# MoE router turned round: x moves, the centroids stand; logits turned back by small fp32 matmuls

## The chip, the cores and the metric

The kernel runs on one core of a Trainium2 chip. The metric is the device time of one launch in microseconds, the median of several runs.

## The reference, cut to what matters

Six stages work in turn on a residual stream of 4 batches x 512 tokens x 256 features: FFN, attention, FFN, MoE, attention, MoE, each on normalised rows. The change touches the MoE stages alone, whose core is

```python
scores = jax.nn.sigmoid(flat @ centroids.T) + bias      # 16 routed experts
vals, idx = jax.lax.top_k(scores, 4)
gating = zeros.at[rows, idx].set(vals)
gating = gating / jnp.clip(gating.sum(-1, keepdims=True), 1e-08)
# out = flat + shared experts(flat) + sum over experts of relu(flat @ w1 + b1) @ w2 * gate
```

The reference is in fp32. Because the top 4 depend on small differences of logits, the kernel works with two parts of each operand, a high one rounded to the reduced type fp32r and a low one that holds the rest.

## The kernel before, in words

**Layout.** `XH` and `XL` hold the high and low part of the normalised x, turned so that the features lie on the partitions: two feature halves f, each 128 x 512 tokens, for the current and the next batch. `W` holds both parts of the expert weights, stacked into 25 tiles of 128 hidden rows (3 of shared, 22 of routed experts; one routed expert has 176 rows, so tiles straddle experts). `CT` holds both parts of the centroids.

**A batch of the MoE phase** runs over the 25 tiles k. On TensorE, `up(k)` makes the hidden rows of tile k (6 matmuls of 512 columns, `three_passes` at L212 to L214, into one of 3 PSUM banks), and `down(k - 4)` multiplies an earlier tile back (4 pairs, L221 and L222, into banks 4 to 7, where they add up over the whole batch). Between them a tile passes through ScalarE (relu, L865, out of PSUM into `HR`), VectorE (times the gates of its experts, L984, into `HF`), ScalarE (`hi`, high part, L878, three tiles behind relu) and POOL (low part, L907). Every engine works through its own list in program order; a wait holds back all that stands behind it on that engine.

**The router** of a batch is made ahead of need. In the first batch of a phase (b = 0) it comes right after `up(0)`; for batch b + 1 it comes in batch b after `up(17)` and ahead of `down(13)`. It takes 24 matmuls (L1015): for each of 4 groups of 128 tokens, two feature halves and three products of parts (high x high, low x high, high x low), with a 128 x 128 piece of x as the stationary operand and 16 columns of centroids moving. They leave tokens on the partitions and 16 logits for each group in PSUM bank 0. ScalarE takes the sigmoid (L847; in its list at k = 1 or, for the next batch, after relu of tile 16), VectorE adds the bias, finds the best four (L935 to L941) and makes the gates (L955 to L965). TensorE transposes the gates (L1022, after `up(3)` in the first batch, after `up(22)` for the next one), ScalarE copies them out (L852, L853), SP writes one copy to memory (L819) and reads each expert's row back, spread over the partitions (L824, `GB`), where VectorE's L984 needs it.

PSUM bank 0 is shared by the logits, the transposed gates and the transposes of the next batch's normalised x (L186, at k = 12 and 14). In the first batch of the second MoE phase, the weight tiles from the ninth on are still to be split into parts by ScalarE and VectorE (L548, L553).

Of the kernel before, what the change touches and what calls it, by code (L numbers as in the profile page):

```python
# [15 lines left out]
F32 = mybir.dt.float32  # L16
# [7 lines left out]
P = 128  # L24
BATCHES = 4
SEQ = 512
# [75 lines left out]
def kernel_program(nc, t, out):  # L102

    with ExitStack() as top:
# [3 lines left out]
        def sem(name):  # L108
            return top.enter_context(nc.semaphore(name))
# [107 lines left out]
        def down_product(pe, h_hi, h_lo, w, first, stop, done):  # L217
# [11 lines left out]
            "rest_zero", "rest_rows", "rest_lo", "gate", "up", "silu", "h", "hh", "hl", "h_used")}  # L229
        ms = {n: sem("m_" + n) for n in tuple(f"raw{k}" for k in range(len(RAW_GROUPS))) + (  # L230
            "w_hi", "w_lo", "const", "zero", "ct_hi", "ct_lo",
            "b2_hi", "b2_lo", "logits", "scores", "gate_steps", "g2", "gt", "gt_ready", "gf", "gd", "gb0", "gb1", "gb2", "gb3",
            "hid", "relu", "h", "hh", "hl", "h_used", "xn_added")}
        a0 = {n: sem("a0_" + n) for n in ATT_SEMS}
        a1 = {n: sem("a1_" + n) for n in ATT_SEMS}


        def start_sync(sp):
# [264 lines left out]
        class MoeWeights:  # L503


            def __init__(self, ctx, phase, occ, ready):
                self.occ, self.ready = occ, ready
                self.ctx, self.phase = ctx, phase

                def right(name, shape, dt=F32):  # L510
                    return ctx.enter_context(nc.sbuf_tensor(f"{name}_{phase}", shape, dt, side="right"))

                self.b1 = right("B1", [P, MT])
                self.b2r = right("B2R", [P, D])
                self.b2 = right("B2", [P, 2, D], F32R)
                self.cr = right("CR", [P, DH, NR])
                self.ct = right("CT", [P, 2, DH, NR], F32R)
                self.rb = right("RB", [P, NR])

                tile = 2 * (DH * P + D)  # L520
                offset = nc.sbuf_top - 4 * tile * MT
                self.w = nc.alloc_sbuf_tensor_at(f"W_{phase}", [P, MT, 2, DH * P + D], F32R, offset=offset)
                self.raw = nc.alloc_sbuf_tensor_at(f"RAW_{phase}", [P, MT, 2, DH * P + D], F32, offset=offset)
                right("EARLY", [P, tile * ready])
                self.right = right
# [38 lines left out]
            def consts_hi(self, act, n):  # L564
                if n == 0:
                    act.wait_ge(ms["const"], 4 * 16 * (self.occ + 1))
                    act.activation(self.ct[:, 0, :, :], self.cr[:], ACT.Copy).then_inc(ms["ct_hi"], 1)
                else:
                    act.activation(self.b2[:, 0, :], self.b2r[:], ACT.Copy).then_inc(ms["b2_hi"], 1)

            def consts_lo(self, dve, n):
                if n == 0:
                    dve.wait_ge(ms["ct_hi"], self.occ + 1)
                    dve.tensor_tensor(self.ct[:, 1, :, :], self.cr[:], self.ct[:, 0, :, :].bitcast(F32),
                                      ALU.subtract).then_inc(ms["ct_lo"], 1)
                else:
                    dve.wait_ge(ms["b2_hi"], self.occ + 1)
                    dve.tensor_tensor(self.b2[:, 1, :], self.b2r[:], self.b2[:, 0, :].bitcast(F32),
                                      ALU.subtract).then_inc(ms["b2_lo"], 1)
# [186 lines left out]
        def moe_phase(phase, occ, e0, mw, att=None):  # L766
# [4 lines left out]
            with ExitStack() as ctx:  # L771
                def mb(name, shape, dt=F32):
                    return sb(ctx, f"{name}_{phase}", shape, dt)

                W, B1, B2, CT, RB = mw.w, mw.b1, mw.b2, mw.ct, mw.rb
                AHEAD = 3
                SC = mb("SC", [P, TT, NR + 8])
                V8 = mb("V8", [P, TT, 8])
                MR = mb("MR", [P, TT, NR + 8])
                GK = mb("GK", [P, TT, NR])  # L780
# [61 lines left out]
                @block.scalar  # L842
                def _(act):

                    def router(r):
                        act.wait_ge(ms["logits"], r + 1)
                        act.activation(SC[:, :, 0:NR], PS[:, 0, 0:TT * NR].rearrange("p (j n) -> p j n", j=TT),  # L847
                                       ACT.Sigmoid).then_inc(ms["scores"], 1)

                    def gates_in(r):  # L850
                        act.wait_ge(ms["gt"], r + 1)
                        act.activation(GF[GROW:GROW + NR, r % 2, :], PS[GROW:GROW + NR, 0, :], ACT.Copy).then_inc(ms["gf"], 1)  # L852
                        act.activation(GT[:, r % 2, :], PS[:, 0, :], ACT.Copy).then_inc(ms["gt_ready"], 1)  # L853

                    for b, par, s, e, g in STEPS:
                        def relu(k):
                            m, w = MORDER[k], MW[MORDER[k]]
                            act.wait_ge(ms["hid"], s * MT + k + 1)
                            if k < HRN:
                                act.wait_ge(ms["h"], ONE + s * RT)  # L860
                            elif k - HRN < ST:
                                act.wait_ge(ms["hl"], ONE + s * MT + k - HRN + 1)
                            else:
                                act.wait_ge(ms["h"], ONE + s * RT + k - HRN - ST + 1)
                            act.activation(HR[0:w, k % HRN, :], PS[0:w, 1 + k % BANKS, :], ACT.Relu,  # L865
                                           bias=B1[0:w, m:m + 1]).then_inc(ms["relu"], 1)

                        def hi(k):
                            m, w = MORDER[k], MW[MORDER[k]]
                            if m >= RT:  # L870
                                act.wait_ge(ms["relu"], ONE + s * MT + k + 1)
                            else:
                                act.wait_ge(ms["h"], ONE + s * RT + k - ST + 1)
                            if k >= 2:
                                act.wait_ge(ms["h_used"], ring(s, MT - 1, k, 2))
                            else:
                                act.wait_ge(y_done, ONE + e * DH)
                            act.activation(HH[0:w, k % 2, :], h_tile(k), ACT.Copy).then_inc(ms["hh"], 1)  # L878

                        for k in range(MT):  # L880
                            if b == 0 and mw.ready <= k + AHEAD < MT:
                                mw.split_hi(act, k + AHEAD)
                            if b == 2 and att and k % 4 == 2 and k // 4 < att.PIECES:
                                att.split_hi(act, k // 4)
                            if k == 1 and b == 0:
                                router(s)
                            if k >= HI_LAG:
                                hi(k - HI_LAG)
                            relu(k)
                            if k == ST and b == 0:  # L890
                                gates_in(s)
                            if k in (13, 15) and g < LAST:
                                ln_hi_one(act, g + 1, 1 - par, k // 2 - 6, 0)
                            if k == 16 and b < BATCHES - 1:
                                router(s + 1)
                            if k == 21 and b < BATCHES - 1:
                                gates_in(s + 1)
                        for k in range(MT - HI_LAG, MT):
                            hi(k)
# [15 lines left out]
                def _(dve):  # L915
# [2 lines left out]
                                   (G2[:, :, 2 * NR:2 * NR + NS].bitcast(F32), 1.0)):  # L918
                        dve.memset(dst, v).then_inc(ms["zero"], 1)
                    dve.wait_ge(ms["const"], CONST * (occ + 1))  # L920
                    dve.wait_ge(ms["zero"], 3 * occ + 3)

                    def best_scores(r):

# [80 lines left out]
                @block.tensor  # L1005
                def _(pe):
                    for b, par, s, e, g in STEPS:
                        def router(r, par):

                            for j in range(TT):  # L1010
                                tok = slice(j * P, (j + 1) * P)
                                for f in range(DH):
                                    dst = PS[:, 0, j * NR:(j + 1) * NR]
                                    for n, (x_, c_) in enumerate(((XH, 0), (XL, 0), (XH, 1))):
                                        mm = pe.matmul(dst, x_[:, par, f, tok], CT[:, c_, f, :],  # L1015
                                                       start=f == 0 and n == 0, stop=f == DH - 1 and n == 2)
                            mm.then_inc(ms["logits"], 1)

                        def gates_transposed(r):
# [25 lines left out]
                        for k in range(MT):  # L1045
# [11 lines left out]
                            if k == 17 and b < BATCHES - 1:  # L1057
                                pe.wait_ge(xl_ready, (g + 1) * DH + DH)
                                router(s + 1, 1 - par)
                            if k == 22 and b < BATCHES - 1:  # L1060
                                gates_transposed(s + 1)
                            if k == LAG:
# [681 lines left out]
```

## Time and profile before

| what | value |
|---|---|
| time, median of 3 runs | 1395.75 us (1394.91 to 1403.49) |
| the profiled execution | 1395.27 us, span 1393.5 us |
| TensorE busy | 1298.4 us, 93% of the span |
| TensorE weight loads | 1000.4 us, 72%, beside the matmuls |
| VectorE, ScalarE, POOL busy | 59%, 45%, 36% |
| mean granted TensorE clock | 0.972 |

A matmul's time runs from its start to a modelled end and overlaps the next one's, so the pace of TensorE is read from the distance of starts, not from durations. The granted clock is a share of full speed, with two levels in this run: 1.00 is 2.4 GHz and 0.50 is 1.2 GHz. The MoE phases run from about 503 to 820 us and from about 1072 us to the end.

### The profile page before, as it was taken

The numbers are of one execution on the slowest core, as the hardware profiler recorded it, in microseconds if no ns is written. First come the engines' busy times: TensorE is split into PE (matmuls) and PEld (weight loads), VectorE is DVE, ScalarE is ACT, GpSimd is POOL, SyncE is SP. The second block draws the span as 40 slices with busy tenths as digits, with TensorE's granted clock in tenths as the row PEclk, the third lists the DMA queues.
The fourth block names the chain that finished last, engine by engine and source line by source line (L and its number), as shares of the span: only waits on it lengthen the run. The fifth ranks groups of instructions, "written<-read, shape, count | busy, mean of one in ns | idle before, by whom it ended". The sixth has DMA issues, their size and how long they took to land. (4 is left out here: it accounts for less than half of the span.)

```text
span 1393.5 us, 20739 instructions
## 1 busy us (share of the span) xinstructions
PE 1298.4 (93%) x7312; PEld 1000.4 (72%) x7312; DVE 817.7 (59%) x2243; ACT 626.8 (45%) x1111; POOL 497.3 (36%) x478
## 2 busy tenths in 40 slices
PE   7999889999979999999999988999997999999998
PEld 4688666666557878888787865666665787878786
DVE  8856588888536735443443349878873664333422
ACT  3443245545624444454444423545554654444443
POOL 0243423323013324453434453153300534344344
PEclk9999989999989999999999998999999999999999
DMA  7200354344050003323221213211201522222223
GB/s 187 59 0 1 51 67 70 51 66 70 2 187 8 1 9 121 113 75 82 69 80 61 97 42 89 63 41 30 47 13 64 160 75 75 77 67 79 69 90 107
DMA packets 57303, 94.58 MB, mean 68 GB/s; under 512 B 13328, under 2 KB 18320, under 8 KB 57008
## 3 DMA queue, kind: packets, MB, share of 16 engines
q1 hardware_dynamic: 51792, 84.03, 21.8%
q0 software_dynamic: 5120, 9.12, 4.1%
q8 instruction: 58, 0.95, 0.3%
q14 instruction: 45, 0.37, 0.1%
q10 hardware_dynamic: 288, 0.11, 0.0%
HBM read 70.54 MB, written 2.36 MB: 52 GB/s over the span
## 5 line engine op out<-in xcount | busy, mean ns | idle before, releaser
L984 DVE TENSOR_TENSOR HFM<-HR,GB 128x512 f32<-128x512 f32 x176 | 139.0, 794 | 332.5 <-ACT HR L865 165.3
L907 POOL TENSOR_TENSOR HLM<-HFM,HHM 128x512 fp32r<-128x512 f32 x176 | 234.5, 1334 | 276.9 <-ACT HHM L878 275.9
L221 PE MATMUL PS<-W,HHM 128*128 128x512 f32 (+1 forms) x800 | 299.0, 407 | 11.3 <-POOL HLM L907 11.3
L1376 ACT ACTIVATE PT<-PS 128x512 f32<-128x512 f32 (+1 forms) x352 | 177.5, 557 | 174.9 <-PE PS L1591 138.1
L1448 DVE CUSTOM_DVE_ANT_0 PS<-PS,MKB 128x128 f32<-128x128 f32 (+3 forms) x512 | 234.0, 522 | 19.1 <-PE PS L1557 18.7
L222 PE MATMUL PS<-W,HLM 128*128 128x256 f32 (+1 forms) x800 | 227.8, 285 | 0.0
L865 ACT ACTIVATE HR<-PS,B 128x512 f32<-128x512 f32 (+1 forms) x200 | 137.6, 688 | 157.9 <-PE PS L214 157.9
L221 PEld LDWEIGHTS PS<-W,HHM 128*128 128x128 f32 (+1 forms) x800 | 153.1, 191 | 57.8 <-POOL HLM L907 21.3
L878 ACT ACTIVATE HHM<-HFM 128x512 fp32r<-128x512 f32 x176 | 111.2, 632 | 139.3 <-PE PS L222 96.1
L212 PE MATMUL PS<-XH,W 128*128 128x512 f32 (+1 forms) x400 | 161.3, 403 | 5.5 <-PEq L583 3.2
L214 PE MATMUL PS<-XL,W 128*128 128x512 f32 (+1 forms) x400 | 160.7, 402 | 0.0
L213 PE MATMUL PS<-XH,W 128*128 128x512 f32 (+1 forms) x400 | 160.1, 400 | 0.0
L222 PEld LDWEIGHTS PS<-W,HLM 128*128 128x128 f32 (+1 forms) x800 | 153.8, 192 | 5.6
L1579 PE MATMUL PS<-QZ,KS 128*128 128x512 f32 (+2 forms) x384 | 134.3, 410 | 15.6 <-ACT PT L1376 10.5
L1557 PE MATMUL PS<-KS,QZ 126*128 126x128 f32 (+3 forms) x512 | 127.3, 363 | 13.0 <-DVE NM L1448 9.7
L1579 PEld LDWEIGHTS PS<-QZ,KS 128*128 128x128 f32 x384 | 68.8, 191 | 45.1 <-ACT PT L1376 35.9
L1557 PEld LDWEIGHTS PS<-KS,QZ 126*128 126x128 f32 x512 | 74.5, 200 | 30.6 <-issue 14.9
L212 PEld LDWEIGHTS PS<-XH,W 128*128 128x128 f32 (+1 forms) x400 | 76.9, 192 | 24.0 <-issue 5.1
L751 POOL TENSOR_TENSOR HL<-HF,HH 128x512 fp32r<-128x512 f32 x40 | 53.4, 1336 | 106.8 <-ACT HH L697 106.8
L214 PEld LDWEIGHTS PS<-XL,W 128*128 128x128 f32 (+1 forms) x400 | 76.2, 190 | 18.8
L213 PEld LDWEIGHTS PS<-XH,W 128*128 128x128 f32 (+1 forms) x400 | 76.5, 191 | 11.5 <-issue 0.2
L1607 PE MATMUL PS<-PT,V 128*32 128x512 f32 (+3 forms) x1024 | 75.5, 436 | 5.2 <-ACT PT L1376 5.2
(150 smaller groups left out, 2176.0 us busy)
## 6 DMA issues: line engine op xcount, KB each, us to landing
GB<-gates SPq DMA_DIRECT2D x64, 256.0 KB, 3.2
RAW<-in_m_w SPq DMA_DIRECT2D x50, 256.0 KB, 5.8
QZ<-QKH SPq DMA_DIRECT2D x128, 64.0 KB, 2.3
GB<-gates SPq DMA_DIRECT2D x32, 224.0 KB, 2.9
GB<-gates SPq DMA_DIRECT2D x32, 192.0 KB, 2.8
KS<-QKH POOLq DMA_DIRECT2D x80, 64.0 KB, 3.6
GB<-gates SPq DMA_DIRECT2D x32, 160.0 KB, 2.5
QZ<-QKL SPq DMA_DIRECT2D x64, 64.0 KB, 3.6
```

What stands on the lines that cost most here:

```text
L212: pe.matmul(psum, w_hi, x_hi, start=start, stop=False)
L213: pe.matmul(psum, w_lo, x_hi, start=False, stop=False)
L214: return pe.matmul(psum, w_hi, x_lo, start=False, stop=stop)
L221: pe.matmul(PS[:, 4 + j, :].rearrange("p (a n) -> p a n", a=2), h_hi[:, tok], w, start=first, stop=False)
L222: mm = pe.matmul(PS[:, 4 + j, 0:D], h_lo[:, tok], w[:, 0, :], start=False, stop=stop)
L865: act.activation(HR[0:w, k % HRN, :], PS[0:w, 1 + k % BANKS, :], ACT.Relu, bias=B1[0:w, m:m + 1]).then_inc(ms["relu"], 1)
L907: pool.tensor_tensor(HL[0:w, k % 2, :], h_tile(k), HH[0:w, k % 2, :].bitcast(F32), ALU.subtract).then_inc(ms["hl"], 1)
L984: dve.tensor_tensor(HF[:, k % 2, :], HR[:, k % HRN, :], GB[:, n % NG, :], ALU.mult).then_inc(ms["h"], 1)
L1376: act.activation(PT[:, m % RING, 0:w], PS[:, st_bank(m), 0:w], ACT.Exp, scale=0.25).then_inc(A["exp"], 1)
L1448: dve.tensor_tensor_reduce(out=src, in0=src, in1=MKB[:, SEQ - n:], scale=-1.0, scalar=-2.0 * PAD, op0=ALU.add, op1=ALU.min, accum_out=NM[: ...
L1557: mm = pe.matmul(PS[:, b0 + h, c0:c0 + n], QZ[0:MAXROW, z, qt * P:(qt + 1) * P], KS[0:MAXROW, kidx(a, z), 0:n], start=True, stop=True)
L1579: pe.matmul(dst, KS[:, kidx(a, z), kt * P:(kt + 1) * P], QZ[:, z + heads[0]:z + heads[-1] + 1, kt * P:SEQ], start=True, stop=False)
```

## The change

The router's product is turned round. Both parts of the centroids, 32 columns, are the stationary operand, and x moves: for each feature half, first XH and then XL, 512 tokens at once, 4 matmuls that add up in 32 rows of PSUM bank 0 (rows 0 to 15 against the high centroids, 16 to 31 against the low ones; low x times low centroids, left out before, is now in the sum). ScalarE copies these 32 x 512 values into `LT`. Then 4 fp32 matmuls with a 32 x 128 piece of `LT` stationary and the 32 x 16 matrix `PAIR` (two identities on top of each other) moving add both halves and turn the tokens back onto the partitions. The sigmoid and all behind it read the same place as before. The new sum stands one tile later than the product on TensorE, and the sigmoid for the next batch one tile later on ScalarE. `CT` is laid out so that both parts of one feature half lie side by side. Three semaphores that nothing waited for in their phase are no longer made.

```diff
--- before.py
+++ after.py
@@ -229,10 +229,10 @@
             "rest_zero", "rest_rows", "rest_lo", "gate", "up", "silu", "h", "hh", "hl", "h_used")}
         ms = {n: sem("m_" + n) for n in tuple(f"raw{k}" for k in range(len(RAW_GROUPS))) + (
             "w_hi", "w_lo", "const", "zero", "ct_hi", "ct_lo",
-            "b2_hi", "b2_lo", "logits", "scores", "gate_steps", "g2", "gt", "gt_ready", "gf", "gd", "gb0", "gb1", "gb2", "gb3",
+            "b2_hi", "b2_lo", "logits_t", "logits_in", "logits", "scores", "gate_steps", "g2", "gt", "gt_ready", "gf", "gd", "gb0", "gb1", "gb2", "gb3",
             "hid", "relu", "h", "hh", "hl", "h_used", "xn_added")}
-        a0 = {n: sem("a0_" + n) for n in ATT_SEMS}
-        a1 = {n: sem("a1_" + n) for n in ATT_SEMS}
+        a0 = {n: sem("a0_" + n) for n in ATT_SEMS if n not in ("rope", "sum")}
+        a1 = {n: sem("a1_" + n) for n in ATT_SEMS if n != "bias"}
 
 
         def start_sync(sp):
@@ -514,7 +514,7 @@
                 self.b2r = right("B2R", [P, D])
                 self.b2 = right("B2", [P, 2, D], F32R)
                 self.cr = right("CR", [P, DH, NR])
-                self.ct = right("CT", [P, 2, DH, NR], F32R)
+                self.ct = right("CT", [P, DH, 2, NR], F32R)
                 self.rb = right("RB", [P, NR])
 
                 tile = 2 * (DH * P + D)
@@ -564,14 +564,14 @@
             def consts_hi(self, act, n):
                 if n == 0:
                     act.wait_ge(ms["const"], 4 * 16 * (self.occ + 1))
-                    act.activation(self.ct[:, 0, :, :], self.cr[:], ACT.Copy).then_inc(ms["ct_hi"], 1)
+                    act.activation(self.ct[:, :, 0, :], self.cr[:], ACT.Copy).then_inc(ms["ct_hi"], 1)
                 else:
                     act.activation(self.b2[:, 0, :], self.b2r[:], ACT.Copy).then_inc(ms["b2_hi"], 1)
 
             def consts_lo(self, dve, n):
                 if n == 0:
                     dve.wait_ge(ms["ct_hi"], self.occ + 1)
-                    dve.tensor_tensor(self.ct[:, 1, :, :], self.cr[:], self.ct[:, 0, :, :].bitcast(F32),
+                    dve.tensor_tensor(self.ct[:, :, 1, :], self.cr[:], self.ct[:, :, 0, :].bitcast(F32),
                                       ALU.subtract).then_inc(ms["ct_lo"], 1)
                 else:
                     dve.wait_ge(ms["b2_hi"], self.occ + 1)
@@ -775,6 +775,8 @@
                 W, B1, B2, CT, RB = mw.w, mw.b1, mw.b2, mw.ct, mw.rb
                 AHEAD = 3
                 SC = mb("SC", [P, TT, NR + 8])
+                LT = mb("LT", [2 * NR, SEQ])
+                PAIR = mb("PAIR", [2 * NR, NR])
                 V8 = mb("V8", [P, TT, 8])
                 MR = mb("MR", [P, TT, NR + 8])
                 GK = mb("GK", [P, TT, NR])
@@ -842,6 +844,10 @@
                 @block.scalar
                 def _(act):
 
+                    def logits_in(r):
+                        act.wait_ge(ms["logits_t"], r + 1)
+                        act.activation(LT[:], PS[0:2 * NR, 0, :], ACT.Copy).then_inc(ms["logits_in"], 1)
+
                     def router(r):
                         act.wait_ge(ms["logits"], r + 1)
                         act.activation(SC[:, :, 0:NR], PS[:, 0, 0:TT * NR].rearrange("p (j n) -> p j n", j=TT),
@@ -882,6 +888,8 @@
                                 mw.split_hi(act, k + AHEAD)
                             if b == 2 and att and k % 4 == 2 and k // 4 < att.PIECES:
                                 att.split_hi(act, k // 4)
+                            if k == 0 and b == 0:
+                                logits_in(s)
                             if k == 1 and b == 0:
                                 router(s)
                             if k >= HI_LAG:
@@ -892,6 +900,8 @@
                             if k in (13, 15) and g < LAST:
                                 ln_hi_one(act, g + 1, 1 - par, k // 2 - 6, 0)
                             if k == 16 and b < BATCHES - 1:
+                                logits_in(s + 1)
+                            if k == 17 and b < BATCHES - 1:
                                 router(s + 1)
                             if k == 21 and b < BATCHES - 1:
                                 gates_in(s + 1)
@@ -918,7 +928,8 @@
                                    (G2[:, :, 2 * NR:2 * NR + NS].bitcast(F32), 1.0)):
                         dve.memset(dst, v).then_inc(ms["zero"], 1)
                     dve.wait_ge(ms["const"], CONST * (occ + 1))
-                    dve.wait_ge(ms["zero"], 3 * occ + 3)
+                    dve.wait_ge(ms["zero"], 4 * occ + 3)
+                    dve.tensor_tensor(PAIR[:], IDENT[0:2 * NR, 0:NR], IDENT[0:2 * NR, NR:2 * NR], ALU.add).then_inc(ms["zero"], 1)
 
                     def best_scores(r):
 
@@ -1005,15 +1016,21 @@
                 @block.tensor
                 def _(pe):
                     for b, par, s, e, g in STEPS:
+
                         def router(r, par):
 
+                            for f in range(DH):
+                                for x_ in (XH, XL):
+                                    mm = pe.matmul(PS[0:2 * NR, 0, :], CT[:, f, :, :], x_[:, par, f, :], start=f == 0 and x_ is XH,
+                                                   stop=f == DH - 1 and x_ is XL)
+                            mm.then_inc(ms["logits_t"], 1)
+
+
+                        def router_sum(r):
+                            pe.wait_ge(ms["logits_in"], r + 1)
+                            pe.wait_ge(ms["zero"], 4 * occ + 4)
                             for j in range(TT):
-                                tok = slice(j * P, (j + 1) * P)
-                                for f in range(DH):
-                                    dst = PS[:, 0, j * NR:(j + 1) * NR]
-                                    for n, (x_, c_) in enumerate(((XH, 0), (XL, 0), (XH, 1))):
-                                        mm = pe.matmul(dst, x_[:, par, f, tok], CT[:, c_, f, :],
-                                                       start=f == 0 and n == 0, stop=f == DH - 1 and n == 2)
+                                mm = pe.matmul(PS[:, 0, j * NR:(j + 1) * NR], LT[:, j * P:(j + 1) * P], PAIR[:], start=True, stop=True)
                             mm.then_inc(ms["logits"], 1)
 
                         def gates_transposed(r):
@@ -1057,6 +1074,10 @@
                             if k == 17 and b < BATCHES - 1:
                                 pe.wait_ge(xl_ready, (g + 1) * DH + DH)
                                 router(s + 1, 1 - par)
+                            if k == 18 and b < BATCHES - 1:
+                                router_sum(s + 1)
+                            if k == 1 and b == 0:
+                                router_sum(s)
                             if k == 22 and b < BATCHES - 1:
                                 gates_transposed(s + 1)
                             if k == LAG:
```

## Rows read from the trace of the kernel before

**Rows 1.** The page: busy times of the engines; the granted clock in 40 slices.
```profile
PE 1298.4 (93%) x7312; PEld 1000.4 (72%) x7312; DVE 817.7 (59%) x2243; ACT 626.8 (45%) x1111; POOL 497.3 (36%) x478
...
PEclk9999989999989999999999998999999999999999
```

**Rows 2.** The waits, whole run: who waited for whom, us, times, longest.
```profile
PE PS L221 <- POOL HLM L907: 11.3, 16, 1.5
```

**Rows 3.** The instructions of line 1015 (ns min/median/max), and who waited for them.
```profile
L1015 PE MATMUL PS<-CT,XH x128: 172/256/361, 506.4 to 1284.6; 128*128 128x16 f32 x128
...
  ACT SC L847: 30.3, 8
```

**Rows 4.** Timeline of TensorE inside a later router: start us, us, instruction.
```profile
634.27 0.26 PE L1015 MATMUL PS<-CT,XL 128*128 128x16 f32 x1
...
634.61 0.26 PE L1015 MATMUL PS<-CT,XL 128*128 128x16 f32 x1
```

**Rows 5.** The chain of waits around the last router: start us, us, what.
```profile
1281.38 0.23 PE PS L214
...
1282.32 2.58 PE PS L1015 x24
1284.90 0.33 PE PS L221
1285.44 0.43 PE PS L221
...
1288.88 0.23 PE PS L213
```

**Rows 6.** Stretches: us, busy of PE, PEld, DVE, ACT, POOL, granted clock, DMA, GB/s.
```profile
505.00:517.00 12.00, 12.00 (x57) 9.79 (x56) 3.30 (x23) 5.82 (x9) 1.29 (x1) 0.78 0.00 0
524.00:530.00 6.00, 4.57 (x22) 3.48 (x22) 4.45 (x8) 3.03 (x6) 3.29 (x3) 1.00 0.49 154
618.00:628.00 10.00, 10.00 (x56) 8.46 (x55) 4.11 (x6) 4.95 (x8) 5.83 (x6) 1.00 0.49 101
633.00:641.00 8.00, 8.00 (x44) 7.17 (x43) 0.83 (x2) 1.95 (x4) 1.47 (x2) 0.79 0.09 35
1073.00:1085.00 12.00, 12.00 (x62) 9.90 (x62) 3.29 (x23) 6.44 (x11) 1.28 (x1) 0.86 1.00 350
```

**Rows 7.** Timeline of TensorE: the transposes of the gates and the next matmul.
```profile
652.47 0.60 PE L1022 MATMUL PS<-IDENT,G 128*128 128x128 f32 x4
652.83 0.48 PE L221 MATMUL PS<-W,HHM 128*128 128x512 f32 x1
```

**Rows 8.** Timeline, first batch of the first MoE phase.
```profile
506.37 0.21 PE L1015 MATMUL PS<-CT,XH 128*128 128x16 f32 x1
...
506.61 0.69 ACT L865 ACTIVATE HR<-PS,B 128x512 f32<-128x512 f32 x1 [7.47 <-PE PS L214]
...
507.31 1.28 ACT L847 ACT_TABLE_LOAD   x1
...
509.39 0.22 ACT L847 ACTIVATE SC<-PS 128x64 f32<-128x64 f32 x1 [0.79 <-PE PS L1015]
...
513.26 0.23 DVE L965 TENSOR_TENSOR G<-GK,G 128x64 fp32r<-128x64 f32 x1
...
515.02 0.60 PE L1022 MATMUL PS<-IDENT,G 128*128 128x128 f32 x4
...
515.93 0.59 ACT L852 ACTIVATE GF<-PS 16x512 f32<-16x512 f32 x1
```

**Rows 9.** Timeline, first batch of the second MoE phase.
```profile
1073.99 0.17 PE L1015 MATMUL PS<-CT,XH 128*128 128x16 f32 x1
...
1076.76 0.22 ACT L847 ACTIVATE SC<-PS 128x64 f32<-128x64 f32 x1 [0.59 <-PE PS L1015]
...
1082.40 0.60 PE L1022 MATMUL PS<-IDENT,G 128*128 128x128 f32 x4
```

**Rows 10.** Timeline of POOL behind a later router.
```profile
638.10 1.28 POOL L907 TENSOR_TENSOR HLM<-HFM,HHM 128x512 fp32r<-128x512 f32 x1 [5.79 <-ACT HHM L878]
```

## The prediction, made before the changed kernel was run

> **What bounds the kernel now.** I read the page first. TensorE is busy 93% of the span and its clock line is not at full everywhere [rows 1]. The list of waits says how much TensorE lacks in the MoE phases: its only repeated wait there is for POOL's low halves, 11.3 us in 16 places of the whole run [rows 2]. So inside a MoE batch TensorE sets the pace, and time taken off its stream is time off the span, unless something else becomes late. The router's line then shows what is to be won: 128 of its 192 matmuls have this form (the other 64 take XL), each turning only 16 columns against a fresh 128x128 weight load, and ScalarE waits for them in all 8 routers, 30.3 us together [rows 3].
>
> The timeline gives the pace: three router matmuls pass in 0.34 us (634.27 to 634.61), 0.112 us each, so the load of the weights and not the 16 columns sets it [rows 4]. 24 of them are 2.69 us at full clock. The chain of waits holds them whole in the batches after the first of a phase, 2.58 us up to the last one's end [rows 5]. It shows a second cost behind them: the matmuls of 512 columns ahead of the router follow each other by 0.235 us (1281.38 to 1282.32 is four of them), those behind it by 0.43, and by 1288.88 at 0.23 again [rows 5]. The stretches say the same: around this router the granted clock is 0.79 over 8 us with TensorE busy for all 8.00, while a stretch of the same work with eight small transposes in it has 1.00, and so has one in which TensorE stood still for 1.43 of 6 us [rows 6]. The level is 1.2 GHz behind the router and 2.4 ahead. All six routers outside first batches have 0.79 over such 8 us (one row stands for them). 0.21 x 8 = 1.68 us is what the low clock costs each time; TensorE wasn't idle before it, it only did sparse work. In the two first batches the clock is also low behind the router (0.78 and 0.86 over 12 us, the former with the start at 1.2 GHz in it) [rows 6].
>
> **The change, part by part.**
>
> *Removed:* 24 router matmuls, 2.69 us of TensorE each time (24 x 0.112).
>
> *Added, the product:* 4 matmuls of 512 moving columns, 4 x 0.235 = 0.94 us [rows 5]. Their stationary side is 32 columns wide instead of 128; no row has that for this type, and I take no gain from it.
>
> *Added, the sum:* 4 fp32 matmuls, stationary 32 rows x 128 columns, 16 columns moving. The trace before has no true fp32 product. The nearest rows: the four fp32 transposes take 0.36 us (652.47 to 652.83) [rows 7], which is the lower bound; the router's own matmul with its load takes 0.112 [rows 4]. If each fp32 product is worked off as two such load and matmul pairs, the sum is 4 x 2 x 0.112 = 0.90 us; as four pairs 1.79 us. I take 0.90, between the ends, since the 16 columns are cheap and only the loads count, and keep 0.36 and 1.79 for the range. The Trainium skill (FP8 and Floating Point Precision, TensorE Precision Notes) says that true fp32 takes four passes through the array; if each pass had its own load, that is the 1.79 us end, and the sum of the savings would be 5.3 us smaller. No row of this trace shows it.
>
> *Added, the copy:* one ScalarE copy of 32x512 out of PSUM; the copy of 16x512 at 515.93 takes 0.59 us [rows 8]. In a later batch ScalarE waited about 5 us at the sigmoid for the old router, and now waits once for the product and once for the sum. With T the start of the product: product done T+0.94, copy to T+1.6, hi(14) to T+2.3, and POOL's 1.3 us [rows 10] to T+3.7. TensorE does down(13) and up(18) (1.40 us each, six intervals of 0.235) by T+3.7, the sum to T+4.6 and only then needs the low half of tile 14. So both new waits are covered: the copy by down(13) and up(18), about 2 us of cover. What is queued behind ScalarE's second wait (sigmoid after the sum) is hi(15), done near T+5.6, its low half near T+7.0; down(15) comes at T+7.4. That cover is thin, 0.4 us. If it failed, TensorE would wait some tenths in each of 6 batches. VectorE's best scores come after its product of tile 17, which waits for the low half of tile 15 at T+7.0, later than the sigmoid; the transposes of the gates are four tiles later. SP and its gate rows follow the transposes and see only an earlier start.
>
> *PAIR* (one small VectorE add a phase) lies in VectorE's wait for the scores. The weights' new order in CT and the three dropped semaphores cost nothing: same instructions and sizes.
>
> *The clock.* The sparse stretch shrinks from 2.69 us to one of about 0.9 us, and it stands apart from the product by 2.8 us of dense work. Short sparse stretches (transposes, 0.36 us) and even the 1.43 us of standstill left the clock at full [rows 6, 7]. I expect the drops behind the router to go: 1.68 us each.
>
> *Later batches, 6 of them:* 2.69 - 0.94 - 0.90 + 1.68 = 2.53 us each, **15.2 us**.
>
> *First batches, 2 of them.* Here the router's answer is needed three tiles later, and the path goes through ScalarE and VectorE. In the first MoE phase the product starts at 506.37; its result can be copied from about 507.5, to 508.1; relu of tile 0 (0.69) waits behind that, to 508.8; then the table load of 1.28 us, to 510.1, against a sigmoid at 509.39 now. From sigmoid to the last gate operation are 4.10 us (509.39 to 513.49) [rows 8], so the gates are ready at 514.2. TensorE would be through up(3) at 506.37 + 0.94 + 1.40 + 0.90 + 2.80 = 512.4 and waits some 1.8 us, a new wait. The transposes start at 514.2 instead of 515.02: 0.8 us. By the same lengths in the second MoE phase: product at 1073.99, sigmoid at 1077.7 instead of 1076.76, gates at 1081.8, transposes instead of 1082.40: 0.6 us [rows 9]. What follows there (gate rows by DMA, POOL's wait) hangs on the transposes, so the gain passes through: **1.4 us**. The clock that is won back in a first batch is swallowed by that wait.
>
> Sum: 15.2 + 1.4 = 16.6 us. The profiled execution took 1395.27 us with a span of 1393.5; the median of the runs is 0.5 us above it. 1395.3 - 16.6 = **1378.7 us**, 1.2% less. A mean granted clock near 0.98, from 0.972, belongs to it.
>
> **The rivals.**
>
> *The sum costs four pairs each, clock kept.* 1.79 us instead of 0.90, 5.3 us in six batches, and a tenth in first batches: 1384 us. For it: no row shows a true fp32 product, and the value taken is a choice between ends; against: nothing in the trace. 0.20.
>
> *The clock still falls behind each router,* because the sum is sparse and the product fills only 32 of the 128 columns of the array. Six times 1.68 us come back: 1378.7 + 10.1 = 1388.8 us. For it: the sparse work at 112 ns a matmul made it fall; against: it is a third as long. The Trainium skill (TensorE: Matmul & The Clock Gate, Part 1) says the gate goes by how busy the engine has recently been; by this page alone sparse but gapless work should not have cost the clock, and by it the drops would have another cause and stay, which gives this rival's time; rows 6 speak against that, as the busy engine fell and the one with a gap did not. 0.13.
>
> *Slower: the sum is dear.* Its place is TensorE's stream behind up(18), with down(14) and the sigmoid behind it; sixteen pairs of load and matmul at the pace of the low clock (0.112 x 0.43 / 0.235 = 0.205 us) are 3.3 us. Then a router has 0.94 + 3.3 against 2.69, with the clock falling as before: +1.55 us in six batches, 9.3 us. In the first batches the sigmoid waits for the sum, to about 512.2 and 1079.8, and the transposes come 1.3 and 1.5 us later than now: 1395.3 + 9.3 + 2.8 = 1407.4 us. The point from which it decides: with the clock falling, a sum above 2.69 - 0.94 = 1.75 us; with the clock kept, above 3.4 us. For it: the clock did fall behind sparse work; against: a row of small fp32 transposes passes at under 0.1 us each [rows 7]. 0.06.
>
> *The new wait of hi(15) is not covered* by 0.4 us, or the first batches give nothing: at most 0.5 us x 6 and 1.4: 1383 us. 0.06.
>
> **How the numbers follow.** Forecast 0.55, its own range 1375.5 (sum at 0.36 us: 6 x 0.54 = 3.2 less) to 1381.5; the rivals 0.20, 0.13, 0.06, 0.06. 8 in 10 is held by 1374 to 1390: the lower end adds a little for a narrow stationary side, the upper takes in the four pairs and the clock that stays low. Over or under 1% is 1381.8 and 1409.7, about what can be told from no change. Faster by over 1%: the forecast and a third of the first and last rival, 0.64; within 1% 0.33, with half of the slower rival, whose 1407.4 us is 0.9% over; slower 0.03.
>
> **What would show it.** Right: eight groups of four 512-column router matmuls 0.235 us apart; the four sums within 0.4 to 1.8 us; 0.43 us intervals gone behind the later routers and 1.00 granted there; a TensorE wait of 1 to 2 us ahead of the transposes of the two first batches, ended by VectorE; the sigmoid in later batches about T+4.6. Wrong: low clock behind product or sum; a TensorE wait for POOL at down(14) or down(15); sums over 2 us.

## The result and the profile after

The changed kernel took 1392.1 us in the median against 1398.16 us for the kernel before in the same comparison (7 runs each); the ratio is 0.9944, with a 95% interval of 0.9926 to 0.9962. It is faster, by 0.56% or about 8 us, where 16.6 us were forecast and the range ended at 1390. The ratio is that of the means (1391.1 and 1399.0 us); the medians are 6.1 us apart. A repetition with more runs gave 0.9957 (0.9942 to 0.9973). The median of the kernel before was 1395.75 us on the runs known at the time of the prediction and 1398.2 with four more: single executions of either kernel spread over 7 to 9 us. The ratios here leave out slow executions, of which there was one, of pad_tiles (1607.63 us).

The page of the profiled execution, 1390.63 us with a span of 1388.8 (busy times of the engines; granted clock in 40 slices; against [rows 1]):

```profile
PE 1287.3 (93%) x7216; PEld 983.6 (71%) x7216; DVE 822.4 (59%) x2245; ACT 630.1 (45%) x1119; POOL 503.3 (36%) x478
...
PEclk9999999999989999999999998999999999999999
```

The instructions by the tiles CT and LT (ns min/median/max), in place of [rows 3]:

```profile
L1024 PE MATMUL PS<-XH,CT x16: 388/392/628, 507.0 to 1279.5; 128*32 128x512 f32 x16
L1024 PE MATMUL PS<-XL,CT x16: 390/395/628, 507.4 to 1279.7; 128*32 128x512 f32 x16
...
L1033 PE MATMUL PS<-PAIR,LT x64: 257/258/278, 510.3 to 1283.6; 32*128 32x16 f32 x64
L849 ACT ACTIVATE LT<-PS x8: 587/588/588, 509.0 to 1280.1; 32x512 f32<-32x512 f32 x8
```

The change does what it says: 32 products and 8 copies in 8 routers. The 64 instructions of the sum are 8 a router, so each of its four fp32 matmuls is two pairs of load and matmul, as taken in the prediction. The timeline of a later batch gives their places (start us, us, instruction):

```profile
632.25 0.39 PE L1024 MATMUL PS<-XH,CT 128*32 128x512 f32 x1
...
633.17 0.40 PE L221 MATMUL PS<-W,HHM 128*128 128x512 f32 x1
633.37 0.59 ACT L849 ACTIVATE LT<-PS 32x512 f32<-32x512 f32 x1 [3.03 <-PE PS L1024]
...
634.55 1.29 POOL L917 TENSOR_TENSOR HLM<-HFM,HHM 128x512 fp32r<-128x512 f32 x1 [4.25 <-ACT HHM L884]
...
636.06 1.06 PE L1033 MATMUL PS<-PAIR,LT 32*128 32x16 f32 x8
637.05 0.50 PE L221 MATMUL PS<-W,HHM 128*128 128x512 f32 x1
637.16 0.23 ACT L853 ACTIVATE SC<-PS 128x64 f32<-128x64 f32 x1 [2.11 <-PE PS L1033]
...
637.98 1.30 POOL L917 TENSOR_TENSOR HLM<-HFM,HHM 128x512 fp32r<-128x512 f32 x1 [2.14 <-ACT HHM L884]
```

The product takes 633.17 - 632.25 = 0.92 us, the sum 637.05 - 636.06 = 0.99 us, and the matmuls behind either follow at the pace of 2.4 GHz. TensorE waits for nothing: down(14) starts at 637.05 and its low half was done at 635.84; down(15) started at 639.94, and its low half was done at 639.28.

**A ledger by marks.** The place where the rest of the gain went is found by comparing the starts of three marks on TensorE in every batch: the first router matmul, the first transpose of the gates (L1022, L1039 after), the first product with B2 at the batch's end (L1071, L1092). The distances are worked out from the timelines, in us; "clean" are the five later routers other than the one made in the first batch of the second MoE phase, where TensorE can also come to wait for split weights.

| stretch | before | changed |
|---|---|---|
| router to gates, clean later batches | 18.19 to 18.23 | 16.03 to 16.04 |
| router to gates, first later router of the second MoE phase | 18.21 | 17.52 |
| gates to B2, same batch | 13.28 to 13.29 | 13.86 to 13.88 |
| B2 to the next router | 46.99, 47.00 | 46.79 to 46.82 |
| B2 to B2, fourth batch (no router) | 73.20, 72.35 | 73.60, 72.72 |
| router to gates, first batches | 8.65, 8.41 | 9.32, 8.47 |
| gates to next router, first batches | 40.73, 42.77 | 39.20, 44.45 |
| B2 of the fourth batch to the next phase's router | 256.5 | 258.7 |

Behind the routers of the changed kernel the clock stays at full, as in this stretch from router to gates (us, busy of PE, PEld, DVE, ACT, POOL, granted clock, DMA share, GB/s):

```profile
632.20:648.30 16.10, 16.10 (x84) 13.12 (x83) 9.13 (x28) 6.97 (x12) 6.93 (x5) 1.00 0.21 66
```

So in this pair of executions the router's own stretch gains 2.19 us, near the 2.53 forecast. But 0.4 us are given back in every batch, even the fourth, in which no router stands; the first batches give nothing; and the first line of the ledger for before, as the next run shows, is that of one execution and not of the kernel.

### The profile page after: what moved, and what is told of

The parts are those of the page before. It is cut to its first block and busy times, and to the rows that moved or that the text cites. A ratio compares the mean times of both kernels' runs of the same rounds, so it can differ in the third digit from the quotient of the medians.

```text
span 1388.8 us, 20565 instructions
## 1 busy us (share of the span) xinstructions
PE 1287.3 (93%) x7216; PEld 983.6 (71%) x7216; DVE 822.4 (59%) x2245; ACT 630.1 (45%) x1119; POOL 503.3 (36%) x478
## 5 line engine op out<-in xcount | busy, mean ns | idle before, releaser
L917 POOL TENSOR_TENSOR HLM<-HFM,HHM 128x512 fp32r<-128x512 f32 x176 | 241.1, 1371 | 258.4 <-ACT HHM L884 257.2
L995 DVE TENSOR_TENSOR HFM<-HR,GB 128x512 f32<-128x512 f32 x176 | 132.9, 761 | 307.9 <-ACT HR L871 154.2
L221 PE MATMUL PS<-W,HHM 128*128 128x512 f32 (+1 forms) x800 | 295.4, 403 | 13.0 <-POOL HLM L917 13.0
L222 PE MATMUL PS<-W,HLM 128*128 128x256 f32 (+1 forms) x800 | 224.4, 280 | 0.0
L212 PE MATMUL PS<-XH,W 128*128 128x512 f32 (+1 forms) x400 | 159.2, 398 | 5.6 <-PEq L583 3.2
L213 PE MATMUL PS<-XH,W 128*128 128x512 f32 (+1 forms) x400 | 158.5, 396 | 0.0
L212 PEld LDWEIGHTS PS<-XH,W 128*128 128x128 f32 (+1 forms) x400 | 75.1, 188 | 25.6 <-issue 5.3
L213 PEld LDWEIGHTS PS<-XH,W 128*128 128x128 f32 (+1 forms) x400 | 75.2, 188 | 10.9
```

The lines of the kernel that those rows point to most:

```text
L212: pe.matmul(psum, w_hi, x_hi, start=start, stop=False)
L213: pe.matmul(psum, w_lo, x_hi, start=False, stop=False)
L221: pe.matmul(PS[:, 4 + j, :].rearrange("p (a n) -> p a n", a=2), h_hi[:, tok], w, start=first, stop=False)
L222: mm = pe.matmul(PS[:, 4 + j, 0:D], h_lo[:, tok], w[:, 0, :], start=False, stop=stop)
L917: pool.tensor_tensor(HL[0:w, k % 2, :], h_tile(k), HH[0:w, k % 2, :].bitcast(F32), ALU.subtract).then_inc(ms["hl"], 1)
L995: dve.tensor_tensor(HF[:, k % 2, :], HR[:, k % HRN, :], GB[:, n % NG, :], ALU.mult).then_inc(ms["h"], 1)
```

## The experiments

**The kernel before, again (before_again).** No edit.

> The kernel before, unchanged, for a second profile. Both theories: ratio 1.000 within 0.003. In its trace the stretch from the router to the transposed gates is 18.2 us in the later batches and from there to the B2 product 13.28 us, as in the first profile, if these are fixed by the program; the attention phases may differ by 1 to 2 us, if the granted clock there is a matter of the moment.

Measured: 0.999 (0.9974 to 1.0006), so no change, as it should be. But the first line of the ledger does not repeat: router to gates is 16.66, 19.80, 16.66, 16.67 and 18.20 us in the clean batches. Stretches of this trace, from router to gates:

```profile
553.60:570.30 16.70, 16.70 (x96) 14.42 (x95) 7.25 (x28) 6.62 (x11) 7.04 (x5) 1.00 0.27 81
630.50:650.40 19.90, 19.90 (x96) 17.01 (x96) 7.25 (x28) 6.61 (x11) 6.47 (x5) 0.83 0.19 67
710.60:727.30 16.70, 16.70 (x96) 14.40 (x95) 7.24 (x28) 6.61 (x11) 7.04 (x5) 1.00 0.26 81
...
1201.20:1217.90 16.70, 16.70 (x96) 14.43 (x95) 7.25 (x28) 6.61 (x11) 7.05 (x5) 1.00 0.24 80
1278.10:1296.40 18.30, 18.30 (x96) 15.65 (x95) 7.25 (x28) 6.61 (x11) 6.48 (x5) 0.91 0.23 74
```

Same program, same 96 matmuls, TensorE busy throughout: behind three of five routers the clock stayed at 2.4 GHz, behind one it was low for twice as long. A drop costs 1.53 to 1.57 us (18.19 to 18.23, less 16.66). The first profile, from which the prediction was made, happened to have one behind every router [rows 6]. The Trainium skill (TensorE: Matmul & The Clock Gate, Part 1) says that the monitor runs free of the kernel, so the point where the clock turns varies from run to run; these two traces agree, with 2 of 5 in one execution and 5 of 5 in the other.

**The changed kernel, again (after_again).** No edit.

> The changed kernel, unchanged. If the +0.59 us at the batch ends (13.87 against 13.28 us from gates to B2 product) and the 0.9 and 2.2 us lost around the second attention phase are properties of the kernel, they stand in this trace too and the ratio is 0.994 to 0.995. If they were chance of one execution, the batch ends or the attention phase are back at the values of before and the ratio may be 0.990 to 0.993.

Measured: 0.9957 (0.9942 to 0.9973). Router to gates is 16.03 or 16.04 us in all five clean batches again, gates to B2 is 13.85 or 13.86 us, and the first-batch gates stand at 8.79 and 8.47 us. So the longer batch ends belong to the kernel and not to one execution, though not to each batch: the fourth one of the first MoE phase took 72.84 us here, against 73.60 in the first trace and 73.20 before. The stretch over the attention phase is 262.1 us here against 258.7 and 256.5: that is no property of the kernel, it moves by several us from one execution to the next.

**The old router in four groups (split_old).** Of the kernel before, in the later batches:

```diff
+def router(r, par, js=range(TT)):  # only the token groups in js
 if k == 17 and b < BATCHES - 1:
-    router(s + 1, 1 - par)
+    router(s + 1, 1 - par, (0,))
+if k == 18 and b < BATCHES - 1:
+    router(s + 1, 1 - par, (2,))
 if k >= LAG:
     down(k - LAG)
+if k in (17, 18) and b < BATCHES - 1:
+    router(s + 1, 1 - par, (2 * (k - 17) + 1,))
```

The semaphore for ScalarE is signalled behind the last group alone, and ScalarE's sigmoid stands at k = 18 instead of 16.

> The old router matmuls, all 24, but in four groups of 6 with dense work (down 13, up 18, down 14) between them, sigmoid two tiles later; first batches as before. Theory A (the low clock behind the router comes from one sparse stretch of 2.7 us): the granted clock stays at 1.00 in later batches and each of the 6 is 1.3 to 1.6 us shorter, 8 to 9.5 us in all, ratio about 0.994, nothing of the arithmetic changed. Rival (any sparse work of this amount costs the clock, or the gain of the change came from the fewer matmuls): ratio 0.999 to 1.001 and 0.79 granted behind the router as before.

Measured: 0.9952 (0.9932 to 0.9971), 1391.18 us in the median: as much as the changed kernel gains, with all 192 old matmuls in place. Two groups and a stretch of this trace:

```profile
635.59 0.17 PE L1015 MATMUL PS<-CT,XH 128*128 128x16 f32 x1
...
636.17 0.48 PE L221 MATMUL PS<-W,HHM 128*128 128x512 f32 x1
...
637.66 0.17 PE L1015 MATMUL PS<-CT,XH 128*128 128x16 f32 x1
...
638.24 0.48 PE L212 MATMUL PS<-XH,W 128*128 128x512 f32 x1
```

```profile
635.60:652.30 16.70, 16.70 (x96) 14.43 (x95) 7.36 (x28) 6.08 (x10) 6.03 (x5) 1.00 0.31 80
```

All five clean stretches have 16.66 or 16.67 us, the value of the batches without a drop in before_again, and 1.00 granted. So the low clock comes from the sparse work in one piece, and it goes when the same work is cut up. It also shows what the arithmetic of the change is worth without the clock: 16.66 - 16.03 = 0.63 us a router.

**The sum twice (sum_twice).** Of the changed kernel:

```diff
-for j in range(TT):
+for j in list(range(TT)) * 2:
     mm = pe.matmul(PS[:, 0, j * NR:(j + 1) * NR], LT[:, j * P:(j + 1) * P], PAIR[:], ...)
```

> The changed kernel with each router sum done twice, the second writing the same again. If the sum costs what it takes on TensorE (0.99 us), the way from router to gates is 17.0 us instead of 16.03 in later batches, +6 us and another 1 us in the first ones. If a sparse stretch of 2 us is long enough to bring the low clock back, some of the 6 are 18 us or more.

Measured: 1.0017 (0.9994 to 1.0041), so the gain is gone. Two of five clean batches have 16.93 us, three have 18.48 to 18.55:

```profile
634.50:653.00 18.50, 18.50 (x92) 15.24 (x91) 7.47 (x28) 6.96 (x12) 6.49 (x5) 0.91 0.22 73
713.60:730.60 17.00, 17.00 (x92) 14.03 (x91) 9.16 (x28) 6.97 (x12) 6.93 (x5) 1.00 0.20 63
```

```profile
638.28 1.95 PE L1033 MATMUL PS<-PAIR,LT 32*128 32x16 f32 x16
640.16 0.60 PE L221 MATMUL PS<-W,HHM 128*128 128x512 f32 x1
...
640.77 0.63 PE L221 MATMUL PS<-W,HHM 128*128 128x512 f32 x1
641.20 0.41 PE L222 MATMUL PS<-W,HLM 128*128 128x256 f32 x1
...
642.70 0.63 PE L212 MATMUL PS<-XH,W 128*128 128x512 f32 x1
```

The second sum costs 16.93 - 16.03 = 0.90 us, and behind a sparse piece of 1.9 us the pairs of down(14) again take 0.64 us instead of 0.35: the drop is back in three of five, at 1.55 to 1.62 us each. That is the prediction's slower rival in small: a dear sum would have lost by its length and by the clock.

**The new router in later batches only (later_only).** The old 24 matmuls and the old order in the first batch of each phase, the change in the others (the first batch's calls of logits_in and router_sum taken out).

> New router in the later batches, the old one in both first batches of a phase. Theory A (the first batches give nothing, since the copy, the later sum and VectorE against POOL hold the gates up there): faster than the changed kernel by 0.5 to 2 us, ratio to before about 0.993. Rival (the first batches do give the 1.4 us forecast): slower than the changed kernel by 1 to 2 us, ratio about 0.9955.

Measured: 0.9939 (0.9922 to 0.9955) against 0.9957 (0.9942 to 0.9973) for the changed kernel in the same comparison. The intervals overlap; it leans to theory A, by which the first batches give nothing, but doesn't decide it. In its trace the gates of the two first batches stand 11.34 and 8.43 us behind the router. What the first batches are worth is read better from the traces of the changed kernel, below.

**Where the tiles lie (pad_tiles, after_last, lt_there, pair_there).** The regular 0.59 us at batch ends came even without a router in the batch, so I looked for what else the change altered, which is the place of the tiles in SBUF. pad_tiles is the kernel before with the two new tiles made and never used:

```diff
 SC = mb("SC", [P, TT, NR + 8])
+LT = mb("LT", [2 * NR, SEQ])
+PAIR = mb("PAIR", [2 * NR, NR])
 V8 = mb("V8", [P, TT, 8])
```

> The kernel before with the two new SBUF tiles, LT and PAIR, made at their place and never used. Theory P (the 0.59 us longer way from the gates' transposes to the B2 product, and 0.2 back behind it, come from where the hidden tiles lie in SBUF, which shifts the race of VectorE and POOL at a batch's end): 13.87 us there in all batches, 72.7 instead of 72.35 us for the fourth. Rival (they come from the work that the change moves): 13.28 and 72.35 as before. Time 0.998 to 1.002 of before.

after_last is the changed kernel with both lines moved behind the hidden tiles (below `HL = mb("HLM", ...)`), lt_there with only PAIR moved, pair_there with only LT moved.

> The changed kernel with LT and PAIR made behind the hidden tiles, so that all others lie where they lay before. Theory P: 13.28 us from gates to B2 product, 0.4 us less in each of 8 batches, 3 us in all, ratio about 0.992. Rival: 13.87 as in the changed kernel, ratio 0.995.

> The changed kernel with LT (2 KB a partition) at its place ahead of the hidden tiles and PAIR (64 bytes) behind them. If a shift of 2 KB is enough to turn the order of POOL and VectorE at the batch ends: 13.87 us from gates to B2 product, ratio 0.995. If the 64 bytes do it: 13.28 us and 0.992.

> The changed kernel with PAIR (64 bytes a partition) at its place ahead of the hidden tiles and LT behind them. If the 64 bytes, which take the hidden tiles off a multiple of 2 KB against where they were, turn the order: 13.87 us, ratio 0.995. If it needs the 2 KB: 13.28 us and 0.992.

| kernel | gates to B2, clean batches | fourth batch of the second MoE phase | ratio |
|---|---|---|---|
| before, before_again | 13.28 to 13.29 | 72.35 | |
| pad_tiles | 13.84 to 13.86 in four, 13.28 in one | 72.72 | 1.0019 (0.9995 to 1.0043) |
| changed, after_again | 13.85 to 13.88 | 72.72 | 0.9944, 0.9957 |
| pair_there | 13.84 to 13.85 | 72.74 | 0.9958 (0.9938 to 0.9977) |
| lt_there | 13.28 to 13.29 | 72.35 | 0.9934 (0.9911 to 0.9956) |
| after_last | 13.27 to 13.28 | 72.35 | 0.9923 (0.9899 to 0.9947) |

The 64 bytes of PAIR ahead of the hidden tiles turn it, the 2 KB of LT do not. PAIR moves every tile made after it, and which of those matters is not shown. After the gates, what a batch end costs is read from POOL and VectorE. First the kernel before again (its own trace; the B2 product stands at 663.63), then the changed one (at 662.16):

```profile
659.40 2.68 POOL L907 TENSOR_TENSOR HLM<-HFM,HHM 128x512 fp32r<-128x512 f32 x2 [1.50 <-ACT HHM L878]
...
660.81 1.82 DVE L984 TENSOR_TENSOR HFM<-HR,GB 128x512 f32<-128x512 f32 x1 [2.08 <-POOL HLM L907]
```

```profile
657.34 3.24 POOL L917 TENSOR_TENSOR HLM<-HFM,HHM 128x512 fp32r<-128x512 f32 x2 [1.49 <-ACT HHM L884]
...
658.75 0.69 DVE L995 TENSOR_TENSOR HFM<-HR,GB 128x512 f32<-128x512 f32 x1 [2.08 <-POOL HLM L917]
```

And the changed kernel with the tiles behind (B2 at 662.79):

```profile
658.56 2.68 POOL L917 TENSOR_TENSOR HLM<-HFM,HHM 128x512 fp32r<-128x512 f32 x2 [1.48 <-ACT HHM L884]
...
659.97 1.82 DVE L995 TENSOR_TENSOR HFM<-HR,GB 128x512 f32<-128x512 f32 x1 [2.06 <-POOL HLM L917]
```

When POOL's first of the two ends, VectorE's product and POOL's next are both ready, within some hundredths of a us. Where POOL goes first, VectorE's takes 1.82 us instead of 0.69; where VectorE goes first, POOL's two take 3.24 instead of 2.68. One of the two stands while the other works. TensorE needs POOL's result sooner, so the second order costs it time; the trace of the changed kernel has a wait for it that before_again lacks:

```profile
660.64 0.50 PE L221 MATMUL PS<-W,HHM 128*128 128x512 f32 x1 [0.29 <-POOL HLM L917]
```

It is the same in all 96 batch ends of the twelve traces: where VectorE's product takes 1.81 or 1.82 us there is no such wait, where it takes 0.69 us there is one, of 0.28 to 0.31 us. With PAIR ahead of the hidden tiles VectorE goes first in 44 of 48, without it in none of 48. The four others are batches of after_again, later_only and pad_tiles (two), so one and the same kernel has both orders: the 64 bytes move the odds of a race.

Net it is 13.87 - 13.28 less the 0.2 us that the next stretch regains, some 0.4 us in each of 8 batches, 3 us in all. The Trainium skill (GPSIMD Engine Reference, Specifications) says that POOL's SBUF interfaces are shared with VectorE and that they contend when a VectorE instruction has two SBUF inputs; both instructions here have two, and the trace agrees with 1.82 against 0.69 us. Why 64 bytes move the race by the last hundredths is not shown.

**Three products in place, no sum (three).** later_only with the tiles behind, and

```diff
-for f in range(DH):
-    for x_ in (XH, XL):
-        mm = pe.matmul(PS[0:2 * NR, 0, :], CT[:, f, :, :], x_[:, par, f, :], ...)
+for f in range(DH):
+    for n, (x_, c_) in enumerate(((XH, 0), (XL, 0), (XH, 1))):
+        mm = pe.matmul(PS[0:NR, 0, :], CT[:, f, c_, :], x_[:, par, f, :], ...)
 ...
-    mm = pe.matmul(PS[:, 0, j * NR:(j + 1) * NR], LT[:, j * P:(j + 1) * P], PAIR[:], ...)
+    mm = pe.transpose(PS[:, 0, j * NR:(j + 1) * NR], LT[0:NR, j * P:(j + 1) * P], IDENT[0:NR, 0:NR])
```

> Old router in the first batches; in the later ones x moves and the three products of parts add up in 16 rows (6 matmuls of 512 columns, 1.40 us), ScalarE copies 16x512 and four fp32 transposes (about 0.3 us) turn them back, no sum. LT and PAIR behind the hidden tiles. Sum of both on TensorE 1.7 us against 0.92 + 0.99 = 1.91: router to gates 15.8 us instead of 16.03, 1.3 us in all, and under theory P 13.28 us at the batch ends: ratio 0.990 to 0.992. If transposes of 16 rows cost as much as the sum, 16.4 us.

Measured: 0.9932 (0.9907 to 0.9956). Router to gates is 15.91 us in all clean batches against 16.07 in after_last: 0.16 us a router are there, a little less than expected, and too few to show in the time: the ratio of 0.990 to 0.992 did not come, and it can't be told from after_last (1389.27 against 1387.78 us). after_last has the lowest ratio of the study, but its interval still overlaps both of the changed kernel's, barely that of the repetition; so do those of lt_there (1386.99 us) and pair_there. The 3 us of the batch ends are thus read from the marks and fit the times, which do not show them by themselves.

## Why the prediction was wrong, point by point

**The reading of the bound** held: TensorE sets the pace in MoE batches, and its stream shrank one for one with the router's stretch.

**Removed, product, sum.** The product took 0.92 us (0.94 forecast), the sum 0.99 (0.90), the copy 0.59, two pairs for each fp32 matmul. The old router was worth 0.63 + 0.92 + 0.99 = 2.54 us in place of 2.69: at full clock it holds TensorE for 2.59 us up to the next matmul's start (553.61 to 556.20 in before_again), and the 24 x 0.112 counted one interval too many. Together 0.63 us a router where 0.85 was forecast: 1.3 us less over six.

**The clock is the step that failed.** It accounts for 3.9 of the 9.7 us that are missing; next comes a cost put at nothing, 3.1 us. "1.68 us is what the low clock costs each time" was right for one drop (1.56 measured) and wrong in "each time". It was taken from a single execution in which all six later routers had one. Counting clean routers over the three traces with the old router in one piece, a drop stood behind 5 of 5, 2 of 5 and, in pad_tiles, 4 of 5. With one of the two being double, that is 12 drops in 15, 0.8 a router, an estimate from three executions that differ much. The mechanism was right: sparse work in one piece lowers the clock, the changed kernel has no drop behind any clean router in six traces of it and its variants (30 routers), cutting the old router up removes it, doubling the sum brings it back. Only the size was off: 0.8 x 1.56 x 5 = 6.2 us where 10.1 had been put in. (Behind the first later router of the second MoE phase a wait of about 1 us for split weights appears when TensorE is earlier, 0.96 us in the changed kernel, and swallows that router's drop: 18.21 us with a drop in before, 18.17 without one but with the wait in before_again. The prediction had counted six equal batches.)

**A cost that was not in the sum:** the place of PAIR ahead of the hidden tiles, 0.4 us in each of 8 batches, 3.1 us. The prediction gave the two new tiles no cost at all and looked only at instructions. after_last, which undoes it, has 0.9923 against 0.9957 and 0.9944, and its ledger shows the 13.28 us again.

**The first batches** were to give 1.4 us and gave about none. The transposes stood 8.65 and 8.76 us behind the router in the two traces of before, 9.32 and 8.79 in those of the change; in the second phase 8.41, 8.42 and 8.47, 8.47. The first phase's figure moves with the clock at its start: pad_tiles and later_only, with the old router there, have 10.61 and 11.34 us, with 0.61 and 0.62 granted from 503 to 515 us against 0.72 in the two traces of before; the changed kernel and its variants with one sum have 8.76 to 9.88 us. The second phase's is steady and decides. The forecast wait of TensorE for the gates is there, 2.04 and 2.03 us. The missing step is in the gate operations (changed kernel, then before):

```profile
514.21 1.26 POOL L917 TENSOR_TENSOR HLM<-HR,HHM 128x512 fp32r<-128x512 f32 x1 [17.14 <-ACT HHM L884]
...
514.49 1.07 DVE L971 TENSOR_TENSOR GK<-GK,GS 128x64 f32<-128x64 f32 x1
...
516.33 0.66 PE L1039 MATMUL PS<-IDENT,G 128*128 128x128 f32 x4 [2.04 <-DVE G L976]
```

```profile
512.55 0.22 DVE L960 TENSOR_TENSOR GK<-GK,GS 128x64 f32<-128x64 f32 x1
```

With the gates later and the hidden tiles earlier, VectorE's operation now meets POOL's first low half and stands for 0.85 us, the same contention as at the batch ends; it does so in both first batches of all five traces with this router and one sum there (1.02 to 1.11 us). In the first of them the product also ran at 1.2 GHz, 1.71 us from 507.01 to 508.72 where 0.94 had been put in. In the second the contention alone leaves the transposes 0.06 us later than before, where 0.6 us earlier was forecast.

**The balance.** Forecast 6 x 0.85 + 10.1 + 1.4 = 16.6. From the marks, as an estimate: 6 x 0.63 = 3.8, clock 6.2, tiles -3.1, first batches 0, together 6.9 us; the two comparisons say 7.8 and 6.0 us (0.56 and 0.43% of 1398 us). The sixth 0.63 is uncertain: from the first router of the second MoE phase to the next gates it took 69.4 to 70.7 us in three traces with the old router in one piece and 69.7 to 70.4 in five of the changed one and its variants. What the trace pair itself adds, 2.2 us in the attention phase, is open: over the traces of kernels with the old router in one piece this stretch took 256.4 to 259.4 us, over the others 256.1 to 262.1, with the clock low there in varying places. An effect of the change on it of a us or so can't be excluded.

**The rivals.** That the sum costs four pairs did not come about (two). The clock did not fall behind each router either, it fell behind none of 30. Nor had the drops a cause beside the router's sparse piece, since split_old, with the same matmuls, has none. The slower rival did not come about; its two halves, length and clock, are seen in sum_twice. The uncovered wait of hi(15) did not: 0.66 us of cover were left, 0.4 had been forecast.

## What to carry to other kernels

A clock drop seen behind a piece of code in one execution is a chance, not a price: take two or three profiles and count before a gain from the clock is put into a sum. Where small matmuls stand in one block, cutting the block up between dense work can win back the clock for a few lines, here about as much as rewriting it did; what the rewriting adds is 0.6 us a router. And a new tile is part of a change: put it behind the tiles that a race between VectorE and POOL uses, and compare distances between marks in batches that the change does not touch.

## What the runs showed of the hardware

- Gapless but sparse TensorE work lowers the granted clock, and not every time: behind 24 router matmuls at 0.11 us in one piece (2.6 us) in 11 of 15, behind a doubled sum (1.9 us) in 3 of 5, behind 0.99 us in none of 30 of the changed kernel and its variants with one sum, behind four pieces of 6 router matmuls (about 0.6 us each) in none of 5. A drop costs about 1.56 us here.
- An fp32 matmul with 32 rows, 128 columns stationary and 16 moving is two pairs of load and matmul; four take 0.99 us. The Trainium skill (FP8 and Floating Point Precision, TensorE Precision Notes) speaks of four passes; the trace has two instructions for each, and whether a pair holds two passes it does not show.
- A stationary side of 32 instead of 128 columns doesn't change the pace of a 512-column matmul: 0.23 us from start to start either way.
- VectorE and POOL instructions with two SBUF inputs each stop one another: 1.82 us for one of 0.69, 1.07 for one of 0.22. Which goes first can hang on 64 bytes of placement (VectorE in 44 of 48 batch ends with them, in none of 48 without), with 0.4 us a batch behind it.
